# Two cross-attention layers: row sums as own steps, maxima by transposes, shorter quantising, another load order, new step tables

## The edit

The steps `ls` hold the row sums that `pv` held, and are placed on their own in TensorE's table; the wait of GpSimd for a free `p_sum` buffer and that of VectorE for the finished sums count `ls` steps, and ScalarE's `st` waits for GpSimd's `ps` of the buffer's last user. The maximum across partitions is taken by a transpose on TensorE (`qT`), a reduction and a broadcast on VectorE, and a transpose back (`qB`). A quantised piece takes three operations in place, not five with a temporary, and the feed-forward weights are quantised in three pieces of 512 columns, not six of 256. The loads are issued in another order, and all tables are new.

```diff
--- before.py
+++ after.py
 PLAN = {
     "PE": """
-        hT:0.0@b6 v:0.1@b01 qk:0.1@b23,q0 qk:0.2@b01,q1 v:0.0@b45 smax:0.3@b23 smax:0.2@b45 smax:0.4@b01 qk:0.0@b23,q2
-        smax:0.5@b01 qk:0.3@b45,q3 smax:0.0@b01 smax:0.1@b23 smax:0.6@b01 mT:0.0@b6 smax:0.7@b23 st:0.0@b01,p0
-        st:0.1@b45,p1 st:0.2@b23,p2 mT:0.1@b6 st:0.3@b01,p3 st:0.4@b23,p4 st:0.5@b45,p5 hT:0.3@b6 hT:0.1@b1 pv:0.0@b0,u0
-        qk:1.3@b12,q0 st:0.6@b34,p0 st:0.7@b56,p1 smax:1.7@b34 qk:1.0@b01,q1 smax:1.6@b23 qk:1.2@b45,q2 smax:1.0@b23
-        qk:1.1@b01,q3 smax:1.5@b23 smax:1.4@b45 smax:1.2@b23 pv:0.1@b6,u1 smax:1.3@b23 smax:1.1@b01 v:1.0@b45 mT:1.1@b6
...
+        hT:0.0@b6 qk:0.0@b01,q0 qk:0.1@b23,q1 qk:0.3@b45,q2 v:0.1@b01 smax:0.2@b23 smax:0.0@b01 smax:0.1@b45 hT:0.1@b6
+        qk:0.2@b23,q3 smax:0.3@b01 v:0.0@b45 smax:0.5@b01 mT:0.0@b6 st:0.0@b23,p0 qk:1.0@b01,q4 st:0.1@b45,p1
+        st:0.2@b23,p2 st:0.3@b45,p3 smax:0.4@b23 smax:0.6@b01 smax:0.7@b45 qk:1.1@b23,q0 hT:0.2@b6 qk:1.2@b01,q1
+        mT:0.1@b5 ls:0.0 qT:0.0@b6 smax:1.2@b23 pv:0.0@b4,u0 smax:1.0@b01 st:0.4@b56,p0 qB:0.0@b4 st:0.5@b23,p1 ls:0.1
+        smax:1.3@b01 st:0.6@b45,p4 smax:1.1@b23 pv:0.1@b6,u1 ls:0.2 st:0.7@b45,p2 pv:0.2@b6,u2 v:1.0@b01 smax:1.5@b45
+        qk:2.0@b23,q2 qk:1.3@b01,q3 mT:1.0@b6 ls:0.3 st:1.0@b45,p0 st:1.1@b23,p1 st:1.2@b01,p3 pv:0.3@b6,u3
+        st:1.3@b01,p5 smax:1.4@b23 pv:1.0@b6,u4 smax:1.7@b01 qk:2.1@b45,q0 smax:1.6@b23 pv:1.1@b6,u5 ls:1.0 mT:1.1@b3
...
     "ACT": """
-        whi:0.0 hT:0.0 whi:0.2 whi:0.1 v:0.1 qk:0.1 qk:0.2 v:0.0 whi:1.0 whi:1.1 qk:0.0 whi:1.2 whi:2.0 qk:0.3 mT:0.0
...
+        whi:0.0 whi:0.1 hT:0.0 whi:0.2 qk:0.0 qk:0.1 qk:0.3 whi:1.0 v:0.1 whi:1.1 hT:0.1 whi:1.2 qk:0.2 whi:2.0 v:0.0
+        mT:0.0 st:0.0 qk:1.0 st:0.1 st:0.2 st:0.3 qk:1.1 hT:0.2 qk:1.2 mT:0.1 u:0.0 st:0.4 st:0.5 st:0.6 u:0.1 st:0.7
...
     "DVE": """
-        stat:0.0@l0 xhat:0.0@x0 wlo:0.0 hT:0.0 wlo:0.2 wlo:0.1 stat:0.1@l0 stat:0.3@l1 csplit:0.0 qk:0.1 qk:0.2 smax:0.3
-        smax:0.4 smax:0.2 smax:0.5 qk:0.0 smax:0.0 smax:0.1 smax:0.6 qk:0.3 smax:0.7 qstat:0.0 xhat:0.1@x0 xhat:0.3@x1
-        stat:0.2@l0 signs:0.0 hT:0.1 hT:0.3 qk:1.3 smax:1.7 smax:1.6 qk:1.0 smax:1.0 qk:1.2 smax:1.5 smax:1.4 smax:1.2
...
+        stat:0.0@l0 xhat:0.0@x0 wlo:0.0 wlo:0.1 hT:0.0 wlo:0.2 stat:0.1@l0 stat:0.2@l1 csplit:0.0 qk:0.0 xhat:0.1@x0
+        qk:0.1 qk:0.3 smax:0.2 smax:0.0 smax:0.1 hT:0.1 smax:0.3 qk:0.2 smax:0.5 qstat:0.0 stat:0.3@l0 signs:0.0
+        xhat:0.2@x0 qk:1.0 smax:0.4 smax:0.6 smax:0.7 xhat:0.3@x0 qk:1.1 hT:0.2 qT:0.0 qk:1.2 smax:1.2 smax:1.0 qB:0.0
+        qscal:0.0 qw:0.1 smax:1.3 qw:0.6 smax:1.1 qw:0.3 smax:1.5 qw:0.4 qk:2.0 qk:1.3 rcp:0.0 qw:0.0 qw:0.5 qw:0.2
...
     "POOL": """
-        rstd:0.0 cpad:0.0 signs:0.0 xb:0.0 vpad:0.0 wlo:1.0 wlo:1.1 rstd:0.1 wlo:2.0 wlo:1.2 rstd:0.3 ps:0.0@s0
-        ps:0.2@s1 ps:0.1@s2 qstat:0.0 ps:0.4@s0 ps:0.3@s2 xb:0.1 xb:0.3 rstd:0.2 ps:0.7@s1 ps:0.5@s2 ps:0.6@s0 xb:0.2
...
+        rstd:0.0 cpad:0.0 vpad:0.0 xb:0.0 rstd:0.1 rstd:0.2 signs:0.0 xb:0.1 wlo:1.0 wlo:1.1 wlo:2.0 wlo:1.2 ps:0.0@s0
+        rstd:0.3 ps:0.1@s1 xb:0.2 ps:0.3@s2 xb:0.3 ps:0.2@s0 ps:0.4@s1 ps:0.5@s0 ps:0.6@s2 ps:0.7@s0 ps:1.0@s0 ps:1.1@s1
...
     "SP": """
-        wo:0.0 x0:0.0 w:0.0 ctx:0.0 w:2.0 misc:0.0 l1:0.0 w:4.0 w:1.0 w:3.0 cols:0.0 w2:1.0 w2:0.0 w:6.0 w:5.0 rput:0.0
+        x0:0.0 cols:0.0 w:0.0 w:1.0 w:2.0 misc:0.0 ctx:0.0 l1:0.0 w:3.0 w:4.0 w:5.0 wo:0.0 w:6.0 w2:0.0 w2:1.0 rput:0.0
         rget:0.0 rput:1.0 rget:1.0 rput:2.0 f1:0.0 rget:2.0 rput:3.0 rget:3.0 wo:1.0 rput:4.0 rget:4.0 rput:5.0 rget:5.0
...
@@ -189,7 +192,7 @@
 
 
 DRAINED_BY = {"qk": "DVE", "smax": "DVE", "wo": "DVE", "ffh": "DVE", "ff2": "DVE", "uT": "DVE",
-              "v": "ACT", "mT": "ACT", "st": "ACT", "pv": "ACT", "hT": "ACT", "ffg": "ACT", "oT": "ACT"}
+              "qT": "DVE", "qB": "DVE", "v": "ACT", "mT": "ACT", "st": "ACT", "pv": "ACT", "hT": "ACT", "ffg": "ACT", "oT": "ACT"}
 
 
 def build(nc, x_in, ctx_in, w3_in, wo_in, wp_in, w2_in, l1_in, ff1_in, ff2_in, cols_in, rows_in, out):
@@ -200,7 +203,6 @@
         for s in steps:
             nth[e, s] = seen.get(s[0], 0)
             seen[s[0]] = nth[e, s] + 1
-    sums_nth = {s: n for n, s in enumerate(s for s in order["PE"] if s[0] == "pv" and s[1] < 8)}
 
     ctx = ExitStack()
     with ctx:
@@ -263,7 +265,7 @@
         mhalf = sb("mhalf", [D, 2])
         rec = sb("l1_recip", [D, 32])
         qs = sb("quant_scalars", [D, 9, 16])
-        qt = sb("quant_temp", [D, 2 * D])
+        q_col, q_row = sb("quant_col", [16, 1]), sb("quant_row", [16, D])
         lanes = sb("lanes", [D, 2, 8])
         sgn = sb("signs", [D, 2, 2])
         zero = sb("zero", [D, 1])
@@ -294,8 +296,8 @@
         w2_loaded = [sem(f"w2_{n}_loaded") for n in range(2)]
         l1_loaded, f1_loaded = sem("l1_loaded"), sem("f1_loaded")
         w_hi, w_lo = sem("w_hi"), {"DVE": sem("w_lo_dve"), "POOL": sem("w_lo_pool")}
-        q_stats, q_all, q_scal, q_quant, sq_hi, sq_lo = (
-            sem(n) for n in ("q_stats", "q_all", "q_scal", "q_quant", "sq_hi", "sq_lo"))
+        q_stats, q_scal, q_quant, sq_hi, sq_lo = (
+            sem(n) for n in ("q_stats", "q_scal", "q_quant", "sq_hi", "sq_lo"))
         dve, pool = sem("dve_chain"), sem("pool_chain")
         out_done = sem("out_done")
 
@@ -452,7 +454,7 @@
                     k, kp = at("ps", s), at("p", ("st", u, i))
                     wait_drained(g, ("st", u, i))
                     for _, u0, i0 in prior["ps", s]:
-                        g.wait_ge(sums_made, sums_nth["pv", u0, i0 // 2] + 1)
+                        g.wait_ge(sums_made, nth["PE", ("ls", u0, i0 // 2)] + 1)
                     g.tensor_tensor(PS[:, k, :, :], Pr[:, kp, :, 0:T], Pr[:, kp, :, T:2 * T], ALU.add).then_inc(ps_done, 1)
                     g.wait_ge(ps_done, n + 1)
                 elif name == "nrm":
@@ -474,10 +476,6 @@
                     link(g.tensor_tensor(x[:, 2 * i, :], x[:, 2 * i, :], rows[:, u, :], ALU.add))
                     g.tensor_tensor(x[:, 2 * i + 1, :], x[:, 2 * i + 1, :], rows[:, u, :], ALU.add).then_inc(xb_done, 1)
                     g.wait_ge(xb_done, n + 1)
-                elif name == "qstat":
-                    g.wait_ge(q_stats, u + 1)
-                    g.partition_all_reduce(qs[:, 1, :], qs[:, 0, :], D, bass.bass_isa.ReduceOp.max).then_inc(q_all, 1)
-                    g.wait_ge(q_all, u + 1)
                 elif name == "signs":
 
                     link(g.memset(lanes[:, :, :], 0.0))
@@ -529,7 +527,7 @@
                     if u < 3:
                         act.wait_ge(w_loaded[3 * u + i], 16)
                     else:
-                        wait_quantized(act, 1, 0, 1, 2, 3)
+                        wait_quantized(act, 1, 0, 1)
                     act.activation(hi, raw, ACT.Copy).then_inc(w_hi, 1)
                 elif name == "hT":
                     wait_made(act, s)
@@ -568,6 +566,9 @@
                 elif name == "st":
                     k = at("p", s)
                     wait_made(act, s)
+                    for _, u0, i0 in prior["p", s]:
+                        if u0 < 8:
+                            act.wait_ge(ps_done, nth["POOL", ("ps", u0, i0)] + 1)
                     act.activation(Pr[:, k, :, :], pair_of(s), ACT.Exp,
                                    scale=float(DH0 if u < 8 else DH1) ** -0.5).then_inc(drained["st"], 1)
                 elif name == "u":
@@ -613,14 +614,11 @@
 
 
 
-                r, width = w.shape
+                r = w.shape[0]
                 sc = lambda k: qs[0:r, k, j:j + 1]
-                t = qt[0:r, 0:width]
-                link(v.tensor_scalar(t, w, sc(8), ROUND, ALU.mult, ALU.add))
-                link(v.tensor_scalar(t, t, -ROUND, sc(3), ALU.add, ALU.max))
-                link(v.tensor_scalar(t, t, sc(4), sc(2), ALU.min, ALU.mult))
-                link(v.tensor_tensor(t, t, w, ALU.subtract))
-                v.tensor_tensor(w, w, t, ALU.add).then_inc(q_quant, 1)
+                link(v.tensor_scalar(w, w, sc(8), ROUND, ALU.mult, ALU.add))
+                link(v.tensor_scalar(w, w, -ROUND, sc(3), ALU.add, ALU.max))
+                v.tensor_scalar(w, w, sc(4), sc(2), ALU.min, ALU.mult).then_inc(q_quant, 1)
                 v.wait_ge(q_quant, n + 1)
 
             for s in order["DVE"]:
@@ -688,7 +686,7 @@
                     v.tensor_reduce(dst.rearrange("p i s -> p s i"), src, AX.X, ALU.max, negate=True).then_inc(drained["smax"], 1)
                 elif name == "rcp":
                     n = nth["DVE", s]
-                    v.wait_ge(sums_made, sums_nth["pv", u, 3] + 1)
+                    v.wait_ge(sums_made, nth["PE", ("ls", u, 3)] + 1)
                     if n:
                         v.wait_ge(r_put, 64 * n)
                     v.reciprocal(Rc[:, :], LB).then_inc(r_done, 1)
@@ -741,13 +739,21 @@
                     v.wait_ge(q_scal, u + 1)
                     if u == 0:
                         quantize(L1[0:D if i < FULL else C, i, :], i, n)
```

(103 more changed lines are left out.)

143 lines of the change are left out of this document (32 added, 111 removed).

## What the kernel has to compute

```python
# layer 0; _attn(x, ctx, ...) = softmax(q k^T / sqrt(d)) v, then @ Wo + bo
h = _ln(x, g1, be1);  x = _attn(h, h, Wq1, Wk1, Wv1, Wo1, bo1) + x
h = _ln(x, g2, be2);  x = _attn(h, context, Wq2, Wk2, Wv2, Wo2, bo2) + x
h = _ln(x, g3, be3);  y = h @ Wp + bp
x = a * gelu(gate) @ W2 + b2 + x            # a, gate: the halves of y

# layer 1: the same three parts, every weight through this
def fake_quant_w(w):
    levels = 255
    delta = (max(w) - min(w)) / levels
    zp = round(-min(w) / delta)
    wq = clip(round(w / delta) + zp, 0, levels)
    wdq = (wq - zp) * delta
    return w + stop_gradient(wdq - w)
```

## Where the time went without the edit

| | |
|---|---|
| median of three | 547.26 us |
| profiled execution, its own time | 544.46 us |
| its span | 542.7 us |
| TensorE matmul busy | 473.4 us (87%) |
| VectorE busy | 355.2 us (65%) |
| ScalarE busy | 295.8 us (55%) |
| GpSimd busy | 198.7 us (37%) |
| mean granted TensorE clock | 0.968 |
| chain that ended last | PE 67%, DVE 20%, issue 5%, ACT 4%, DMA 2% |
| GpSimd folding `ps` (L456) | 64 times, 82.4 us |
| VectorE quantising, third and fourth line of five (L622, L623) | 28 operations, 15.7 us |
| KB per load, in the queue's order | wo 512, first x 128, w0 (query) 512, ctx 384, w2 (value) 512, rows 384, other x 384, l1 384 and 96, w4 384, w1 (key) 512, w3 512, cols 14, then five more |

### Profiler output for the unedited kernel

How to read it: one execution, slowest core, us unless ns; L and a number is a source line. 1 busy time by engine, 2 the same in 40 slices (tenths; PEclk the granted TensorE clock), 3 DMA queues, 4 the chain that set the end, 5 groups by cost and what they waited for, 6 DMA issues and landing times.

```text
span 542.7 us, 12589 instructions
## 1 busy us (share of the span) xinstructions
PE 473.4 (87%) x5104; PEld 365.8 (67%) x5104; DVE 355.2 (65%) x550; ACT 295.8 (55%) x394; POOL 198.7 (37%) x250
## 2 busy tenths in 40 slices
PE   0379877799999986989999999889898899999885
PEld 0267655678877874767788787769676576586674
DVE  3485899584565799983626544886779757736452
ACT  1266444327366362365382853685785676567651
POOL 7355344425658454344445455251210101100120
PEclk9998999899999998999999999999999898779998
DMA  8600003003004030103030030210000000000000
GB/s 269 194 1 3 1 2 80 1 1 80 1 19 102 2 80 1 40 1 80 1 82 1 2 80 3 61 20 1 1 2 2 1 2 1 1 1 11 1 12 19
DMA packets 11944, 17.17 MB, mean 32 GB/s; under 512 B 880, under 2 KB 9936, under 8 KB 11888
## 3 DMA queue, kind: packets, MB, share of 16 engines
q1 hardware_dynamic: 11888, 16.37, 11.7%
HBM read 15.71 MB, written 0.66 MB: 30 GB/s over the span
## 4 chain that ended last, share of the span: by engine, by line
PE 67%; DVE 20%; issue 5%; ACT 4%; DMA 2%; SPq 1%; POOL 0%; DVEq 0%; POOLq 0%; ACTq 0%
PE banks L929 8%; PE banks L782 7%; PE banks L783 6%; PE banks L784 6%; PE banks L804 6%; PE banks L947 6%; PE banks L957 5%; DVE negmax_l L688 3%; DVE negmax L688 3%; PE banks L985 3%; PE banks L912 3%; PE banks L880 3%; PE banks L800 3%; PE banks L870 3%; ACT p L571 2%
## 5 line engine op out<-in xcount | busy, mean ns | idle before, releaser
L571 ACT ACTIVATE p<-banks 128x1024 f32<-128x1024 f32 x128 | 125.1, 1025 | 47.4 <-PE banks L804 29.9
L456 POOL TENSOR_TENSOR p_sum<-p 128x512 f32<-128x512 f32 x64 | 82.4, 1287 | 96.7 <-PE banks L938 41.9
L688 DVE TENSOR_REDUCE negmax<-banks 128x4 f32<-128x1024 f32 x64 | 76.1, 1218 | 25.2 <-PE banks L870 24.9
L688 DVE TENSOR_REDUCE negmax_l<-banks 128x4 f32<-128x1024 f32 x64 | 75.8, 1220 | 23.5 <-PE banks L880 23.5
L577 ACT ACTIVATE u<-banks 128x512 f32<-128x512 f32 x48 | 28.8, 599 | 67.5 <-PE banks L929 50.7
L929 PE MATMUL banks<-p,v 128*32 128x256 f32 x1024 | 61.9, 382 | 2.1 <-ACT max_rows L563 1.2
L467 POOL TENSOR_SCALAR var_eps<-bn_mv 128x2 f32<-128x2 f32 x24 | 5.3, 221 | 157.9 <-DVE bn_mv L654 157.1
L782 PE MATMUL banks<-h_hi,wqkv_hi 128*128 128x256 f32 x176 | 54.9, 312 | 6.6 <-DVE h_lo L667 4.5
L673 DVE TENSOR_TENSOR qk_lo<-banks,qk_hi 128x1024 fp32r<-128x1024 f32 x32 | 39.0, 1220 | 28.5 <-ACT qk_hi L544 28.4
L544 ACT ACTIVATE qk_hi<-banks 128x1024 fp32r<-128x1024 f32 x32 | 32.8, 1024 | 38.1 <-PE banks L784 38.0
L783 PE MATMUL banks<-h_hi,wqkv_lo 128*128 128x256 f32 x176 | 50.8, 288 | 0.0
(11 more groups left out here) (169 smaller groups left out, 1029.1 us busy)
## 6 DMA issues: line engine op xcount, KB each, us to landing
r<-r_scratch SPq DMA_DIRECT2D x16, 512.0 KB, 6.4
...
wqkv_lo_raw<-in_wk SPq DMA_DIRECT2D x1, 512.0 KB, 12.0
wp_lo_raw<-in_wp SPq DMA_DIRECT2D x1, 512.0 KB, 14.5
r_scratch<-r_rows SPq DMA_DIRECT2D x32, 4.0 KB
...
```

Of the source, the lines that this page charges most:

```text
L456: g.tensor_tensor(PS[:, k, :, :], Pr[:, kp, :, 0:T], Pr[:, kp, :, T:2 * T], ALU.add).then_inc(ps_done, 1)
L571: act.activation(Pr[:, k, :, :], pair_of(s), ACT.Exp, scale=float(DH0 if u < 8 else DH1) ** -0.5).then_inc(drained["st"], 1)
L688: v.tensor_reduce(dst.rearrange("p i s -> p s i"), src, AX.X, ALU.max, negate=True).then_inc(drained["smax"], 1)
```

## Timing with the edit

Faster: a run takes 6.8% less time than it did.

The kernel after takes 505.69 us (median of four, 503.43 to 511.01) against 545.9 us for the kernel before (539.04 to 547.28): about 40 us less. The ratio over all executions is 0.932, 95% interval 0.9184 to 0.9456 (the two medians alone give 0.926).

A forecast was written before the change was run, and what follows sets the result against it. The prediction took TensorE to bound the kernel, busy 473.4 of 542.7 us, so only its 69 us of idling could go. Its terms: 547 - 10 (start) - 7 (quantising) = 530 us, range 518 to 541.

The forecast's parts named there:

- the parts that it put at nothing: Row sums split from the products, two short transposes, and new tables in the steady part: each counted as no gain.
- The start, 10 us: Kernel start: columns land by about 7 us, first projection matmul near 11.5 instead of 23.01 us; 10 us off the path.
- The shorter quantising, 7 us: VectorE's quantised pieces: two dropped operations took 15.7 us; 7 of TensorE's 18 us idle there counted as gain.
- The transposes, nothing: Maximum across partitions: the two transposes are short, so nothing counted for them.
- The new tables, nothing: Steady part, TensorE busy 37 to 40 of each 40 us: tables may cost or give some us; nothing counted.
- The way to the other side, 554 us by badly paired steps: 16 attention units: TensorE waits 1.5 us more in each, 24 us, ending at 554 us; chance of slower 0.05.

## Looking back

### Why the prediction was right or wrong

The prediction said 530 us (518 to 541) from 547 us; measured are 505.69 us. The direction was right, and the gain of 40 us was more than twice the 17 us forecast. The measured gain has three causes of similar size. The new load order is worth about 10 us (11 alone, 9.4 when taken out of the new kernel). The shorter quantising is worth 15 to 17 us (16.7 alone, 14.9 when taken out). The remaining 13 to 15 us come from taking the all-reduce off GpSimd together with the new tables and the row sums as steps in them: with loads and quantising alone, in the old tables, the kernel took 521.1 us, with everything 505.69 us (15.4 us, or 13 us when each is taken against the kernel before on its own chip), and TensorE's idle time fell from 49.5 to 40.4 us. So of the 23 us of gain that the prediction missed, 8 to 10 lie in the term for the quantising and 13 to 15 in the parts that it put at nothing.

**The start, 10 us: right.** The prediction counted the kilobytes ahead of the first projection and put its first matmul near 11.5 us instead of 23.0 us; it runs at 10.04 us. The new load order alone, in the old tables, took 535.42 us beside 546.68 us. One step of the working doesn't hold: 1,166 of 4,700 KB in proportion of 19.64 us is 4.9 us, not the 7 us written. The term doesn't hang on it.

**The shorter quantising, 7 us: a right mechanism, mis-sized; it measured 16.7 us.** The prediction took the two dropped operations' 15.7 us, found VectorE the busy engine where they lie and gave TensorE back 7 of its 18 us of idle time there. With three operations instead of five and nothing else, the kernel took 529.98 us beside 546.68 us. TensorE's idle time fell by 8.7 us, near the 7 counted, all of it in two of the three stretches (5.5 and 3.4 us; nothing at 60 to 80 us). The term that was missing is the clock. Before, TensorE had no matmul for 2.7 and 3.1 us in these two stretches and its granted clock then fell to 0.50; with three operations both falls were gone, some 3.3 us by the estimate from the 1 us windows. The mean granted clock of the executions was 0.956 to 0.971 before and 0.971 to 0.993 with three operations. Why it rose outside these stretches too is not shown; one profile of each kernel has its largest falls at different places after 440 us. VectorE's own busy time fell by only 11.0 us (355.2 to 344.2), not 15.7: part of the dropped operations' time had been waiting beside GpSimd (an operation of 0.29 us took 1.40 us there), and some of those that are left take longer now (one scale operation 1.22 us on average, 0.66 us before).

**The transposes, nothing: wrong, together with the step about the tables.** The prediction called the two transposes short, at each of the two maxima, and gave nothing for the all-reduce of 0.39 us that they replace. GpSimd was in fact held 13.2 us or more at each of the two all-reduces, as the idle time before and behind it showed in the profile before. The kernel before had no matmul waiting for it, since its tables used the maximum only 12 and 6.9 us after it was ready. The tables of the new kernel could not bear it: with the all-reduce back, the kernel took 527.69 us, TensorE waiting 20.9 us for GpSimd's folded rows.

The Trainium skill, GPSIMD Engine Reference, section Instruction dispatch, states that the first call to freshly loaded GpSimd code costs about 6 us without a visible instruction; the trace agrees (5.80 us ahead of the first all-reduce, 5.96 us ahead of the second). About 7 us more come behind each (6.97 and 7.14 us).

**The new tables, nothing: right for the tables alone, wrong for the whole.** The four corners, with new loads and three operations in all of them:

| | all-reduce on GpSimd | transposes |
|---|---|---|
| old tables | 521.1 us | 527.85 us |
| new tables, row sums as steps | 527.69 us | 505.69 us |

As placed, neither helps alone, each costs about 7 us, and together they take off 13 to 15 us. In the old tables a freed GpSimd had nothing that it could start: with the transposes there, it stood 13.9 us soon behind the place of the first all-reduce, for TensorE's row sums, which were still the last part of the products, and 14.2 us at the place of the second, for ScalarE. In the new tables its longest stop at these two places is 4.0 us. The step that failed is the one that priced each part by itself, put the row sums, the transposes and the tables at nothing, and added: in these runs they were worth 13 to 15 us, and only together. The kernels in the table's other two corners (transposes in the old tables, all-reduce in the new ones) had the steps in places that I chose, so their costs are upper bounds, and whether one part alone could help at a better place is not shown; the difference between the first corner and the last isn't touched by that.

**The way to the other side, 554 us by badly paired steps: didn't come.** The nearest to it were the new tables without their parts: with the old loads, five operations and the all-reduce they took 548.14 us, with 79.1 us of idle time. But the waits seen there, 14.0 us of VectorE for the all-reduce and 12.2 and 9.4 us of TensorE, lie at the two all-reduces and are not 1.5 us in each attention unit.

**What stays open.** Of the 40 us, 28.9 are idle time in the profiles; the rest fits the clock, since the busy time of the same matmuls follows it (473.4 us at a mean of 0.968, 468.8 at 0.976, and 459.2 at 1.000 in the new kernel with the old loads). Before, the mean granted clocks of the executions lie between 0.956 and 0.978; after, between 0.976 and 0.997. In the last third the clock of both falls to 0.50 for up to 14 us (450 to 453 us and 467 to 481 us before, 376 to 389 us after) though TensorE had idled at most 0.6 of the 2 us ahead of it. No run isolates that; the new tables don't force it, as the new kernel with the old loads held 1.00 from 360 to 480 us. How the last 13 to 15 us divide between the table's order and the freedom of the row sums is open too.
